# Residual rows stored from ScalarE's queue, their gathers at other places in GpSimd's order, and the sixth split ahead of an addition

## What was changed

The stores of the `x1` rows are issued by ScalarE, behind its last 16-bit cast of each group, and no longer by SyncE. GpSimd issues the first half of the gathers of `x1` rows ahead of the gathers of the first quarter, and the second half behind the gathers of the third quarter. VectorE splits the tile of unit 5 ahead of the addition of unit 2.

```diff
@@ SyncE @@
-            def store_result(g):
-
-                for i in range(KC):
-                    wait_result(sp, g, i)
-                for a in range(NA):
-                    tok = slice(CPA * BPT * g, CPA * BPT * (g + 1))
-                    sp.dma_start(x1_rows[a, :, tok].rearrange("(k p) n -> p k n", p=P),
-                                 u[:, g % 2, :, CPA * a:CPA * (a + 1), :].rearrange("p k h b -> p k (h b)")).then_inc(s_res[g], 16)
...
-            store_result(0)
             load_steps(2)
-            store_result(1)
             load_steps(3)
...
             load_toeplitz(2)
             load_toeplitz(3)
-            store_result(2)
-            store_result(3)
             store_rows(0)
             store_rows(1)
@@ GpSimd @@
+            gather_x1(0)
             gather(0)
-            gather_x1(0)
             gather(1)
+            gather(2)
             gather_x1(1)
-            gather(2)
             gather(3)
@@ ScalarE @@
+            def store_result(g):
+
+                for a in range(NA):
+                    tok = slice(CPA * BPT * g, CPA * BPT * (g + 1))
+                    act.dma_start(x1_rows[a, :, tok].rearrange("(k p) n -> p k n", p=P),
+                                  u[:, g % 2, :, CPA * a:CPA * (a + 1), :].rearrange("p k h b -> p k (h b)")).then_inc(s_res[g], 16)
...
                 result_hi(g, KC - 1)
+                store_result(g)
             spread(NT - 1)
             turned_hi(NT - 1)
             for i in range(KC):
                 result_hi(NT - 1, i)
+            store_result(NT - 1)
@@ VectorE @@
             heads_split(HQ)
             conv_out(C // 2 - 1)
+            heads_split(HQ + 1)
             heads_out(HQ - 2)
-            for m in range(HQ + 1, UNITS):
+            heads_out(HQ - 1)
+            for m in range(HQ + 2, UNITS):
                 heads_split(m)
                 heads_out(m - 2)
```

## What the kernel has to compute

```python
# first step: a session's linear map over channels, GELU, a second map, then a linear layer with routed low-rank parts
x1 = x + L0_ffn(L0_cond(x, session, lens, seq_len))

# second step: a long convolution along time, one kernel per channel (done by FFT in the reference)
kernel = 2.0 * einsum('hn,hnl->hl', Cs, exp(P)).real
y = irfft(rfft(x1 * mask, n=2 * L) * rfft(kernel, n=2 * L))[..., :L]
y = (y + x1 * mask * D[:, None]) * mask

# then 16 heads of 32 rows over a permutation of the 512 time steps
t = y.reshape(b * l, 512)[:, perm].reshape(b * l, 16, 32)
t = gelu(einsum('bhd,hdm->bhm', t, up))
t = einsum('bhm,hmd->bhd', t, down)
out = x1 + t.reshape(b * l, 512)[:, unperm]
```

## Baseline

| what | value |
|---|---|
| median of 3 runs | 191.19 us (188.83 to 192.32) |
| the profiled execution's own time | 189.43 us |
| its span in the profile | 187.5 us |
| TensorE matmuls busy | 162.5 us (87%) |
| VectorE busy | 127.8 us (68%) |
| ScalarE busy | 81.4 us (43%) |
| GpSimd busy | 74.0 us (39%) |
| DMA | 40.90 MB, mean 218 GB/s |
| chain that ended last, by engine | PE 42%, DMA 19%, DVE 18%, ACT 9% |

### Profiler output for the unedited kernel

One profiled execution on the slowest core, in us unless ns is written; L12 is line 12 of the kernel. 1 busy time (PEld: TensorE's weight loads), 2 busy tenths in 40 slices (PEclk: granted clock), 3 DMA queues, 4 the chain that ended last, 5 costly groups with the idle time before them and its releaser, 6 DMA issues.

```text
span 187.5 us, 4189 instructions
## 1 busy us (share of the span) xinstructions
PE 162.5 (87%) x1649; PEld 85.8 (46%) x1660; DVE 127.8 (68%) x329; ACT 81.4 (43%) x118; POOL 74.0 (39%) x106
## 2 busy tenths in 40 slices
PE   7946869699999999999999999899889989799720
PEld 2512544146545455446348445899756442112100
DVE  5579979839978799997465733544573687888510
ACT  0437945656062642522453014100056448899900
POOL 3477882746120043200063007002777762286430
PEclk9978999999999999999999999999999999999995
DMA  3999998000066000651189999995899999078760
GB/s 97 258 328 323 376 372 194 2 0 0 3 224 225 5 0 0 224 200 34 14 245 343 349 348 350 367 383 201 276 310 344 400 410 374 21 183 349 302 280 8
DMA packets 32179, 40.90 MB, mean 218 GB/s; under 512 B 6592, under 2 KB 24160, under 8 KB 32160
## 3 DMA queue, kind: packets, MB, share of 16 engines
q1 hardware_dynamic: 27464, 27.55, 45.4%
q0 software_dynamic: 3968, 12.98, 18.7%
q10 hardware_dynamic: 728, 0.10, 0.3%
HBM read 27.96 MB, written 12.66 MB: 217 GB/s over the span
## 4 chain that ended last, share of the span: by engine, by line
PE 42%; DMA 19%; DVE 18%; ACT 9%; issue 6%; SPq 2%; ACTq 1%; POOL 1%; DVEq 0%; POOLq 0%
PE duo L1186 16%; DMA y_rows<-wb 6%; PE duo L1195 5%; DMA ph<-y_rows,yrow_sb 4%; PE duo L1365 4%; ACT hid L715 4%; DMA seq_sb<-in_seq_len 3%; DMA y_rows<-c_hi 3%; PE duo L1344 3%; DVE tmask L814 3%; ACT hid L617 3%; DMA toep<-y_rows,yrow_sb 2%; PE duo L1148 2%; PE duo L1163 2%; PE duo L1139 2%
## 5 line engine op out<-in xcount | busy, mean ns | idle before, releaser
L715 ACT ACTIVATE hid<-duo 128x1024 f32<-128x1024 f32 x32 | 31.0, 1021 | 29.1 <-PE duo L1365 28.2
L1186 PE MATMUL duo<-c_hi,wb 128*128 128x512 f16 x128 | 41.6, 379 | 0.6
L552 POOL TENSOR_TENSOR u_lo<-u,u_hi 128x512 bf16<-128x512 f32 x15 | 17.2, 1163 | 59.1 <-ACT u_hi L643 59.1
L617 ACT ACTIVATE hid<-duo,bias_h 128x512 f32<-128x512 f32 x32 | 19.6, 691 | 19.8 <-PE duo L1127 19.8
L1186 PE MATMUL duo<-c_lo,wb 128*128 128x512 bf16 x53 | 20.1, 379 | 0.0
L1186 PEld LDWEIGHTS duo<-c_hi,wb 128*128 128x128 f16 (+1 forms) x128 | 12.5, 98 | 16.5 <-issue 3.4
L940 DVE SCALAR_TENSOR_TENSOR u<-duo,bb_col,u 128x512 f32<-128x512 f32 x16 | 11.4, 745 | 9.8 <-PE duo L1195 9.7
L1376 PE MATMUL duo<-hid,down_sb 128*32 128x512 f32 x128 | 17.0, 605 | 1.0 <-ACT hid L715 1.0
L1365 PE MATMUL duo<-tmask,c_t 32*128 32x512 f16 (+1 forms) x192 | 13.2, 377 | 4.5 <-DVE tmask L1080 2.6
L643 ACT CAST u_hi<-u 128x512 f16<-128x512 f32 x16 | 9.7, 624 | 14.5 <-DVE u L940 14.4
L484 POOL DMA_INDIRECT w_raw<-in_w_sess,row_w x12 | 11.6, 968 | 7.8 <-DVE row_w L753 4.4
(11 more groups left out here) (208 smaller groups left out, 306.0 us busy)
## 6 DMA issues: line engine op xcount, KB each, us to landing
x_sb<-in_x SPq DMA_DIRECT2D x16, 256.0 KB, 6.1
u<-in_x_steps SPq DMA_DIRECT2D x4, 1024.0 KB, 5.3
x_rows<-u SPq DMA_DIRECT2D x8, 512.0 KB, 5.3
x_sb<-k_rev SPq DMA_DIRECT2D x16, 256.0 KB, 5.7
toep<-k_rev SPq DMA_DIRECT2D x8, 256.0 KB, 5.0
y_rows<-c_hi SPq DMA_DIRECT2D x4, 512.0 KB, 8.3
toep<-in_w_base_t SPq DMA_DIRECT2D x1, 1024.0 KB, 8.1
ph<-k_rev SPq DMA_DIRECT2D x4, 256.0 KB, 6.0
```

Source lines behind the costliest of these rows:

```text
L552: nc.gpsimd.tensor_tensor(u_lo[:, i, :, b], u[:, g % 2, i], u_hi[:, i, :, b], ALU.subtract).then_inc(s_ul, 1)
L617: nc.scalar.activation(hid0[:, (4 * m + r) % 8, :], cond_banks(m)[r][:, :], ACT.Gelu, bias=bias_h[:, 4 * m + r:4 * m + r + 1]).then_inc(s_ ...
L715: nc.scalar.activation(hid1[:, 2 * v % 8:2 * v % 8 + 2, :], ps_u(v)[:, :, :], ACT.Gelu).then_inc(s_ug, 1)
L1186: mm(acc[:, :], w[:, k, P * i:P * (i + 1)], c[:, g % 2, k, :], start=(k == 0 and w is wb_hi and c is c0_hi), stop=False, skip_group_check= ...
```

## Measured

New time over old: 1.0332, so slower.

| | before | after |
|---|---|---|
| median, us | 189.68 (188.83 to 192.32, 6 runs) | 196.99 (194.90 to 198.29, 6 runs) |
| ratio to before, 95% interval | | 1.0332 [1.0274, 1.0391] |
| the profiled execution's own time, us | 189.43 | 194.90 |
| its span, us | 187.5 | 193.1 |
| mean granted TensorE clock | 0.978 | 0.956 |

The ratio leaves disturbed executions out; the medians do not. The change made the kernel slower by 3.3%. That is about 6.3 us of the 189.68; the two profiled executions differ by 5.6 us of span.

The account below looks back on a forecast made before the run. The prediction followed a chain of waits through the convolution's quarters to HBM and back, then ScalarE's nearly back-to-back GELUs. It summed 2.2 us lost minus 1.3 us gained to +0.9 us, about 192.1 us, range 188.3 to 196.0.

Parts of the forecast that it names:

- the price at the first quarter: TensorE's wait for the first quarter's gather: four 512 KB gathers put in front of it, counted as 2.2 us lost.
- The free DMA time: Stretch from 127 us, DMA share 0.51: about 2.5 us free to absorb part of the gathers' 5.5 us.
- The earlier landing: Residual stores land earlier, overlapping part of the other 3 us on the first quarter, so 2.2 us is counted.
- What the price falls on: The other 3 us fall on the first quarter's store and gather: transfers share engines and GpSimd issues in order.
- The 11.46 us store and the 8.33 us gather of the third quarter: Third quarter's transfers on the chain of waits: look costly, but most of their length is slack behind ScalarE's GELUs.
- the tail's gain: ScalarE's gaps of 0.57 and 0.77 us: earlier third-quarter gathers and the sixth split give back at most 1.3 us.
- The eight store issues on ScalarE: ScalarE's eight store issues replace SyncE's; counted as nothing.
- The strongest way to a slower end: Residual stores on ScalarE's queue land late, GpSimd holds first-quarter gathers 5.5 us and more: about 196 us, chance 0.21.

## Looking back

### Why the prediction was wrong

The forecast was 192.1 us, +0.9 us on the earlier median of 191.19 us, range 188.3 to 196.0; measured were 196.99 us, ratio 1.0332 [1.0274, 1.0391].

**The main cause.** The first half of the `x1` gathers stands ahead of the first quarter's gathers in GpSimd's order. With these four gathers alone put back behind the first quarter's, and all else left changed, the kernel took 189.43 us, ratio 0.9994 [0.9956, 1.0033]; with these four alone moved and nothing else changed, 197.07 us, ratio 1.0382 [1.0333, 1.0432]. On TensorE the first unit of the head network waits for a tile gathered from the first quarter of the convolution's output. That wait, counted from the end of the 22 channels of the convolution that TensorE does ahead of it, grew from 1.16 to 6.36 us.

**The budget of the profiled executions**, 5.6 us from 187.5 to 193.1 us: 5.20 us more idle time ahead of the first unit, 1.55 us more from the first to the third unit, 0.97 us less from there to the end, and 0.18 us less up to the end of the 22nd channel.

**The step that failed: the price at the first quarter.** It was named as the place, and sized as 5.5 us for 2.1 MB of transfer, less 2.5 us of free DMA time, less a part for an earlier landing of the residual stores: 2.2 us. It measured 5.20 us. Neither deduction held as counted, and the price fell elsewhere:

- *The free DMA time.* It lay behind 127 us, but the gathers read rows whose store landed at 126.7 us. In the microsecond from 127 us the DMA engines were busy 0.21, while GpSimd got its first gather under way. Over 127 to 132 us the DMA share rose from 0.51 to 0.73, so about 1.1 of the 2.5 us were filled, and 0.62 of the 2.1 MB had moved when the first quarter's gather was issued. When free time can begin to be filled was set by the landing of the rows and by GpSimd's issue, and the forecast did not compare the two.
- *The earlier landing.* The last `x1` rows, stored from ScalarE's queue, landed 8.2 us ahead of the end of the 22nd channel's convolution; from SyncE's queue, with only the gathers moved, 8.1 us ahead. From 122 to 127 us the DMA engines were full with either queue (share 1.08 before, 1.07 after), and nothing was won.
- *What the price falls on.* The forecast laid it on the first quarter's store and gather. The store took 4.8 us, 5.26 us before. All of it fell on the gather: issued 2.36 us later, because GpSimd issues in program order and the issue of the four gathers ahead of it lasted from 127.52 to 132.61 us, and 2.67 us longer in flight. With the four gathers cut to 32 KB each, TensorE's wait was 2.92 us, so 3.44 us of the 5.20 us went with the bytes and 1.76 us with the wait and the order.

The tile issued behind the 2.1 MB took 7.35 us, and 3.60 us with those gathers cut to 32 KB; all of them go through GpSimd's one queue. The Trainium skill's page "DMA: Bandwidth & Descriptors", section "Two DMAs through the same engine are not ordered", says that within one queue of one DMA engine the descriptors start in order. The two times agree with that.

**The term that was missing: the clock.** The forecast ended TensorE's loss with the stall. But behind 6.36 us without a matmul the granted clock was 0.50, the 1.2 GHz level and not 2.4 GHz, and the first unit's twelve matmuls took 1.47 us instead of 0.83. With 30 filler matmuls in the stall, so that only 0.55 us stayed idle, the clock held and the stretch from the first to the third unit fell from 8.03 to 6.48 us, its length before. The fall costs 1.55 us. This was read from one trace; the run's ratio, 1.0248 [1.0148, 1.0348], is too wide to show it by itself, and in the other traces with a fall the same stretch lost 0.92 to 2.40 us. The Trainium skill's page "TensorE: Matmul & The Clock Gate", section "What's actually happening", says that a gate in front of the array passes the full clock or half of it, by how busy the engine has been of late. The granted clock of 1.00 before the stall and 0.50 behind it agrees.

**What was right.** The 11.46 us store and the 8.33 us gather of the third quarter on the chain were called mostly slack, and the tail's gain at most 1.3 us; it gave back 0.97 us. But not for the forecast's reason alone: with only the four first-half gathers moved, and the third quarter's gathers and the sixth split as before, the tail was already 0.65 us shorter, because the units started later; with those two edits in and the four gathers put back it was 0.28 us shorter. The 0.97 us inside the forecast's bound are thus in part luck. The eight store issues on ScalarE, counted at nothing, showed no cost: the ratio of 0.9994 has them in. The strongest way to a slower end was given as 196 us, with the first quarter's gathers held back for the whole 5.5 us. They were held back, but the reason was another: it did not need the stores on ScalarE's queue to land late. That its number is near 196.99 us is in part luck too, as it starts from the earlier median of 191.19 us (189.68 us over six runs) and has no term for the clock.

With the gathers back in place, the new order of the others did not help measurably: in the one profiled execution the wait ahead of the first unit was 0.33 us (1.16 us before) and the rest of the span 0.28 us shorter, but over all runs the interval shows no gain. There a gap of 0.75 us appeared on ScalarE at 169.34 us: VectorE waited for the fourth quarter's tile, whose gathers now stand behind the second half's. This follows from that run's trace; no run tested it alone.

### What to carry to other kernels

An engine that issues gathers in program order is a queue: what is put in front must be ready earlier than what it passes, or the wait of the one becomes the wait of the other. Before filling free transfer time, compare when it is free with when the filler's own input lands. A stall on TensorE costs more than its length if the clock falls behind it (here twelve matmuls took 1.47 us and not 0.83), so price the matmuls that follow at the lower clock as well.

### What the runs showed of the hardware that was not expected

The granted clock held at 1.00 behind idle stretches of 0.33, 0.55 and 1.16 us on TensorE. It fell to 0.50 behind 2.12 us that followed 24 matmuls of 512 columns, and behind 2.92 us. The loss did not grow with the stall: from the first to the third unit it was 2.40 us behind 2.92 us of idle time, 1.55 us behind 6.36 us and 0.92 us behind 6.19 us, each in one trace.

Profiled executions ended the 22nd channel's convolution between 134.92 and 137.83 us. This spread of 2.9 us arises ahead of the place where these kernels differ most and is half as large as the effect. It goes with the clock in the first step: the mean granted clock from 10 to 40 us was 0.94 in the three traces that ended it at 134.92, 135.10 and 135.86 us, 0.89 in those at 135.62 and 136.35 us, 0.83 at 136.91 us and 0.81 at 137.83 us. What lowered the clock there was not looked into.
